# A gated cross-attention and expert kernel: VectorE's step in another order, weights loaded at other steps, the last inverses spread by matrix products

## The chip, the cores and the metric

The kernel runs on one core of a Trainium2 chip. The metric is the time of one execution on the device in microseconds, as the median of several runs. The engines are named as in the profile: PE (TensorE), DVE (VectorE), ACT (ScalarE), POOL (GpSimd), and SP, whose queue carries most transfers. Each takes its instructions in order; semaphores order the engines among each other.

## The reference, cut to what matters

```python
x = x + tanh(g_xattn) * attention(layernorm(x), ctx)      # 32 batches of 128 rows, D = 256, 16 heads of 16, causal
# attention: q, k, v projections with biases; softmax(q k / 4 + mask) v; dense projection with bias
h = layernorm(x)                                          # 4096 rows
e = argmax(h @ router_w);  w = max of softmax(h @ router_w)          # 14 experts
x = x + tanh(g_ffn) * w * (gelu(h @ w1[e] + b1[e]) @ w2[e] + b2[e])  # F = 512
```

## The kernel before

**Attention** is a software pipeline over 32 batches. Every engine runs `step(t)` for t = 0 to 34: twelve steps written out, a loop of 4 times 4 steps (t = 12 to 27), and seven written out again. In step t different batches stand at different stages. With b = t - 3, c = t - 4, d = t - 6 and f = t - 7, a step does this:

- PE: `scores(b)` into banks 0 to 3, `dense(d)` (needs DVE's normalised rows), values, keys, `attend(c)`, queries, `turn_maxima(b)` (needs DVE's `split(b)`), on every second step `ranks(f)`, `transpose_rows`, then `key_scores(b)` (the scores once more, transposed, with the row maxima subtracted).
- DVE: `normalise(d)`, the four `maxima` of b (one for each bank), `split(b)` (the maxima as three bf16 parts), `residual(d)`, `row_stats` and `row_moments` (the second layernorm), `normed` (the first), and the routing: `choose` finds the expert of two batches, `rank_copy` and `close_route` their places. Routing is done for pairs, so `rank_copy` and `close_route` stand in even steps and `choose` in odd ones.
- POOL: masked keys, `rstd`, the biased residual, `guarded_rows` to `finish_logits` (the router's logits, after DVE's moments), `merge(c)`, and a scatter of names.
- ACT: exponentials, evictions, and loads of the down weights W2 of the 14 experts.

**The softmax's inverses** go by DMA. `attend` gives the sums of the exponentials spread over partitions; `keep_heads` copies them; SP's `move_sums` gathers them into a small tile (two transfers), DVE takes the `reciprocal`, SP's `store_inverses` writes them to memory (two transfers) and `spread_inverses` reads them back, each repeated to its head's 16 columns. `normalise` multiplies by that. SP's steps run about two ahead of the others, and each transfer's wait holds up all that is behind it on SP. For batches 30 and 31 there was another way: `spread_sums` (PE, by a 0/1 matrix that POOL built) and `reciprocal_wide` over all 256 columns.

**The experts** follow: tokens sorted by expert fill 25 full slots of 128 and 14 mixed ones; the first ten slots take tokens of the first 24 batches only, so that they can start while the last batches are finished. `up_in`, `up` and `down` are PE's parts of a slot, `norm`, `up` and `result` DVE's.

## Time and profile before

| | |
|---|---|
| median of 3 runs | 521.1 us (520.55 to 524.45) |
| the profiled execution | 517.12 us, its span 515.3 us |
| busy share of the span | PE 89%, DVE 62%, POOL 57%, ACT 46% |
| granted TensorE clock, mean | 0.968 |

The profile is of one execution. "Idle before, releaser" names what ended the idle time of an engine. Matmuls are pipelined, and their ends are modelled.

### The profile page before, as it was taken

The numbers are of one execution on the slowest core, as the hardware profiler recorded it, in microseconds if no ns is written. First come the engines' busy times: TensorE is split into PE (matmuls) and PEld (weight loads), VectorE is DVE, ScalarE is ACT, GpSimd is POOL, SyncE is SP. The second block draws the span as 40 slices with busy tenths as digits, with TensorE's granted clock in tenths as the row PEclk, the third lists the DMA queues.
The fourth block names the chain that finished last, engine by engine and source line by source line (L and its number), as shares of the span: only waits on it lengthen the run. The fifth ranks groups of instructions, "written<-read, shape, count | busy, mean of one in ns | idle before, by whom it ended". The sixth has DMA issues, their size and how long they took to land.

```text
span 515.3 us, 18700 instructions
## 1 busy us (share of the span) xinstructions
PE 458.9 (89%) x6295; PEld 364.3 (71%) x6295; DVE 320.3 (62%) x1077; ACT 236.1 (46%) x714; POOL 292.5 (57%) x545
## 2 busy tenths in 40 slices
PE   7798898889999999999989996778779999999992
PEld 4687786768778777877877774677669999555551
DVE  2447576667878777787876875647335643555540
ACT  3166644646666656556665552503213232234440
POOL 5255645567676677666767754526565565444322
PEclk9899988999999999999999998879999999999997
DMA  8125645344131231232132015767679888798600
GB/s 254 61 61 179 219 150 170 129 140 107 56 109 58 61 96 53 73 93 73 53 87 57 26 34 156 245 223 204 191 211 325 287 237 271 244 317 252 194 15 6
DMA packets 52304, 74.41 MB, mean 144 GB/s; under 512 B 21002, under 2 KB 39696, under 8 KB 52241
## 3 DMA queue, kind: packets, MB, share of 16 engines
q1 hardware_dynamic: 37072, 33.36, 21.3%
q10 hardware_dynamic: 10160, 30.23, 18.3%
q0 software_dynamic: 5008, 10.01, 6.9%
q8 instruction: 36, 0.59, 0.5%
q14 instruction: 28, 0.22, 0.2%
HBM read 64.00 MB, written 10.24 MB: 144 GB/s over the span
## 4 chain that ended last, share of the span: by engine, by line
PE 64%; DVE 12%; DMA 7%; issue 6%; SPq 4%; POOL 2%; another core or an unknown queue 2%; ACT 1%; DVEq 0%; POOLq 0%
PE bank L1582 7%; PE bank L1590 7%; PE bank L1754 6%; PE bank L1774 6%; PE bank L1689 5%; PE bank L1625 5%; PE bank L1604 5%; PE bank L1666 4%; DVE negmax L1235 4%; PE bank L1705 4%; PE bank L1795 3%; DMA sums<-arena 3%; DMA inverse_rows_of<-inverses 2%; PE bank L1684 2%
## 5 line engine op out<-in xcount | busy, mean ns | idle before, releaser
L1235 DVE TENSOR_REDUCE negmax<-bank 128x4 f32<-128x512 f32 x128 | 81.3, 675 | 26.4 <-PE bank L1666 26.0
L932 ACT ACTIVATE arena<-bank 128x512 f32<-128x512 f32 x128 | 66.1, 603 | 51.1 <-PE bank L1695 47.9
L697 POOL DMA_INDIRECT out<-g_out,g_name x39 | 39.0, 1000 | 61.8 <-DVE g_name L1190 48.3
L1774 PE MATMUL bank<-arena 128*128 128x128 f32 x512 | 71.9, 284 | 0.9 <-DMA arena<-wk 0.9
L1774 PEld LDWEIGHTS bank<-arena 128*128 128x128 f32 x512 | 65.8, 194 | 9.7 <-issue 6.4
L890 ACT ACTIVATE hid_t<-bank,w_ring 128x128 f32<-128x128 f32 x100 | 28.5, 369 | 75.8 <-PE bank L1582 49.4
L1582 PE MATMUL bank<-g_xt,w_ring 128*128 128x128 f32 x400 | 52.0, 286 | 8.9 <-DVE g_xt L1178 7.9
L676 POOL TENSOR_TENSOR arena<-arena,C 128x256 f32<-128x256 f32 x64 | 39.5, 639 | 33.3 <-PE bank L1695 30.6
L1582 PEld LDWEIGHTS bank<-g_xt,w_ring 128*128 128x128 f32 x400 | 49.6, 201 | 10.5 <-issue 10.1
L1201 DVE SCALAR_TENSOR_TENSOR g_out<-bank,g_name,g_out 128x256 f32<-128x256 f32 x39 | 18.8, 483 | 60.6 <-PE bank L1590 29.4
L1754 PE MATMUL bank<-arena 128*128 128x270 f32 x128 | 39.2, 430 | 10.1 <-DVE arena L1265 6.3
L1590 PE MATMUL bank<-W,hid_t 128*128 x200 | 47.9, 383 | 0.0
L688 POOL DMA_INDIRECT g_rows<-token_rows,fetch_idx x39 | 39.2, 1006 | 11.5 <-issue 7.1
L667 POOL DMA_INDIRECT token_names<-name,pos x32 | 34.5, 1077 | 15.1 <-issue 6.3
L1689 PE MATMUL bank<-arena 32*128 32x128 f32 x1024 | 41.7, 288 | 1.1 <-issue 0.5
L1666 PE MATMUL bank<-arena 32*128 32x256 f32 x512 | 38.6, 390 | 0.9 <-issue 0.9
L1590 PEld LDWEIGHTS bank<-W,hid_t 128*128 128x128 f32 x200 | 36.5, 193 | 4.0
L1754 PEld LDWEIGHTS bank<-arena 128*128 128x128 f32 x128 | 22.8, 197 | 23.4 <-ACT arena L932 8.5
L784 POOL TENSOR_TENSOR arena<-arena 128x256 f32<-128x256 f32 x32 | 23.4, 731 | 25.1 <-DVE rows L1285 19.1
L713 POOL TENSOR_TENSOR arena<-arena 128x256 f32<-128x256 f32 x32 | 23.4, 730 | 24.9 <-ACT arena L945 24.8
L1689 PEld LDWEIGHTS bank<-arena 32*128 32x128 f32 x1024 | 35.7, 195 | 2.6 <-issue 2.6
L915 ACT ACTIVATE hid_t<-bank,w_ring 128x64 f32<-128x64 f32 x56 | 18.3, 327 | 36.8 <-PE bank L1614 19.1
(192 smaller groups left out, 1001.6 us busy)
## 6 DMA issues: line engine op xcount, KB each, us to landing
w_ring<-w1b ACTq DMA_DIRECT2D x20, 642.0 KB
w_ring<-w1b ACTq DMA_DIRECT2D x14, 514.0 KB
W<-w ACTq DMA_DIRECT2D x14, 512.0 KB, 4.9
arena<-w1b SPq DMA_DIRECT2D x14, 512.0 KB, 9.0
token_rows<-rows SPq DMA_DIRECT2D x32, 129.0 KB, 4.4
arena<-x SPq DMA_DIRECT2D x32, 128.0 KB
w_ring<-xt SPq DMA_DIRECT2D x8, 512.0 KB, 4.8
arena<-ctxt SPq DMA_DIRECT2D x31, 128.0 KB, 2.6
```

The costliest lines, as they stand in the source:

```text
L667: pool.indirect_dma_start(out=token_names, out_offset=bass.IndirectOffsetOnAxis(ap=pos[:, b.slot:b.slot + 1], axis=0), in_=name[:, b.slot, ...
L676: ins = pool.tensor_tensor(k_masked[:, n.par, ch, :, :], k_t[:, ch, :].rearrange("p (o s) -> p o s", o=1).to_broadcast([P, HT, P]), const( ...
L688: pool.indirect_dma_start(out=g_rows[:, r, :], out_offset=None, in_=source, in_offset=bass.IndirectOffsetOnAxis(ap=fetch_idx[:, r:r + 1], ...
L697: pool.indirect_dma_start(out=out_rows, out_offset=bass.IndirectOffsetOnAxis(ap=g_name[:, r, 0:1], axis=0), in_=g_out[:, r, :], in_offset= ...
L932: act.activation(probs_t[:, q, :, :].rearrange("p v s -> p (v s)"), bank[4 + q][:, :], ACT.Exp).then_inc(probs_ready, 1)
L1235: dve.tensor_reduce(negmax[:, b.par, q * HQ:(q + 1) * HQ], bank[q][:, :].rearrange("p (v k) -> p v k", v=HQ), axis=AX_X, op=ALU.max, negat ...
L1582: ins = pe.matmul(hid_bank[r][:, f * P:(f + 1) * P], w_ring[:, r, at:at + P], g_xt[:, RING[r], ch, :], start=(ch == 0), stop=(ch == DC - 1))
L1590: ins = pe.matmul(y_bank[r][:, 0:D], hid_t[:, RING[r], ch, :], W2[:, bass.ds(ex, 1), ch, :].rearrange("p e n -> p (e n)"), start=(ch == 0) ...
L1666: ins = pe.matmul(bank[q][:, ch * HT * P:(ch + 1) * HT * P], q_t[rt, b.par, ch, :], k_masked[rt, b.par, ch, :, :].rearrange("p v k -> p (v ...
L1689: pe.matmul(bank[4 + q][:, v * P:(v + 1) * P], k_masked[rt, b.par, v // HT, v % HT, :], q_t[rt, b.par, v // HT, :], start=False, stop=False)
L1754: ins = pe.matmul(at[:, 0:WIDE], attn_t[:, ch * P:(ch + 1) * P], wd_sb[:, ch, :], start=(ch == 0), stop=(ch == DC - 1))
L1774: ins = pe.matmul(at[:, half_ * P:(half_ + 1) * P], w[:, ch, half_ * P:(half_ + 1) * P], src[:, ch, :], start=(ch == 0), stop=(ch == DC - 1))
```

## The change

On DVE the step is written in another order: `reciprocal`, then `choose` or `close_route`, come directly after `normalise`; the four maxima and `split` follow without a break; `normed`, `residual` and the statistics come behind them. `choose` moves from the end of step t - 1 to the start of step t, `close_route` from step t - 1 to the start of step t, and `reciprocal` from before `normalise` to after it. In the first step with scores (t = 3) `fold_gate` and `widen_router` also come behind the split. The 14 loads of W2 stood two at a time in steps 5 to 11 and now stand one at a time in steps 4 to 11, 12, 16, 20, 24, 28 and 30. The load of the transposed x (512 KB every fourth step) is two halves in two steps. Batches 29, 30 and 31 get their inverses from `gather_sums` (PE turns the sums so that a partition is a row), `reciprocal_last` (16 columns, then a copy to 256) and `spread_inverses` (PE turns them back); the copy of batch 29's sums by SP and its way through memory are gone, as are POOL's 0/1 matrix and `reciprocal_wide`.

```diff
             def step(t):                                   # VectorE
+                if c.ok() and not ending:
+                    reciprocal(c)
+                if f.ok() and f.par == 1:
+                    choose(f)
+                if g.ok() and g.par == 1:
+                    close_route(g)
                 if b.ok():
-                    for q in range(QUADS // 2):
+                    for q in range(QUADS):
+                        if ending and q == QUADS - 1:
+                            reciprocal_last(late, bank[5])
                         maxima(b, q)
+                    split(b)
...
-                    for q in range(QUADS // 2, QUADS):
-                        maxima(b, q)
-                    split(b)
...
-                if e.ok() and e.par == 1:
-                    choose(e)
-                if c.ok() and not (t.static and t.n == 34):
-                    reciprocal(c)
...
+            def reciprocal_last(c, at):
+                dve.wait_ge(sums_spread, 2 * c.n - 57)
+                wait(dve, inverses_stored, 29 * 32)
+                link(dve.reciprocal(inverses[:, :], at[:, 0:H]))
+                dve.tensor_copy(wide_inverses.rearrange("p (h r) -> p h r", h=H),
+                                inverses[:, :].rearrange("p (h o) -> p h o", o=1).to_broadcast([P, H, DH])
+                                ).then_inc(inverses_ready, 1)
...
+            def gather_sums(c, at):                        # TensorE
+                pe.wait_ge(sums_kept, c.n + 1)
+                for e_ in range(HT):
+                    source = (1 - e_) * DH
+                    for g in range(DC):
+                        ins = pe.matmul(at[:, g * HG + e_:(g + 1) * HG:HT], with_sums[:, e_, g * P:(g + 1) * P],
+                                        ident[:, source:P:VB], start=True, stop=True)
+                ins.then_inc(sums_spread, 1)
+
+            def spread_inverses(c, at):
+                pe.wait_ge(inverses_ready, c.n + 1)
+                for g in range(DC):
+                    ins = pe.matmul(at[:, g * P:(g + 1) * P], wide_inverses[:, g * P:(g + 1) * P], ident,
+                                    start=True, stop=True)
+                ins.then_inc(sums_spread, 1)
...
-                if t.static and 5 <= t.n < 12:             # ScalarE
-                    for e in (2 * (t.n - 5), 2 * (t.n - 5) + 1):
-                        act.dma_start(W2[:, e, :, :].rearrange("p c n -> p (c n)"), w2[e]).then_inc(experts_loaded, 16)
+                if t.static and 4 <= t.n < 12:
+                    load_down(t.n - 4)
+                if not t.static and t.k == 0:
+                    load_down(t.i + 5)
+                if t.static and t.n in (28, 30):
+                    load_down(t.n // 2 - 2)
```

DVE in step 10, one of those in which the routing of a pair is chosen next, before (from `normalise` to the third instruction of `split`; `negmax` are the maxima):

```order
L1265 TENSOR_TENSOR arena<-arena 128x256
L1235 TENSOR_REDUCE negmax<-bank 128x4 x2
L1285 TENSOR_TENSOR rows<-bank,arena 128x256
L1289 TENSOR_TENSOR summed<-bank,x_logits 128x14
L1388 BN_STATS stats<-rows 128x6
L1257 TENSOR_SCALAR arena<-arena,moments,rstd 128x256
L1394 BN_AGGR rows<-stats 128x2
L1235 TENSOR_REDUCE negmax<-bank 128x4 x2
L1246 CAST max_parts<-negmax 128x4x4
L1248 TENSOR_TENSOR max_rest<-negmax,max_parts 128x16
L1250 CAST max_parts<-max_rest 128x4x4
L1252 TENSOR_TENSOR max_parts<-max_rest,max_parts 128x4x4
```

and the same step now, from `normalise` on:

```order
L1266 TENSOR_TENSOR arena<-arena 128x256
L1328 RECIPROCAL inverses<-sums 128x16
L1372 TENSOR_REDUCE route_max<-logits 128x2
L1375 TENSOR_TENSOR route_eq<-logits,route_max 128x28
L1376 TENSOR_TENSOR shifted<-logits,route_max 128x28
L1378 TENSOR_TENSOR route_order<-route_eq,C 128x28
L1382 TENSOR_REDUCE route_pick<-route_order 128x2
L1385 TENSOR_TENSOR onehot<-route_order,route_pick 128x28
L1236 TENSOR_REDUCE negmax<-bank 128x4 x4
L1247 CAST max_parts<-negmax 128x4x4
L1249 TENSOR_TENSOR max_rest<-negmax,max_parts 128x16
L1251 CAST max_parts<-max_rest 128x4x4
```

The five instructions between the two pairs of maxima are behind the split now, and seven that stood at the end of the step before are ahead of the maxima.

PE in the last step, 34, from `dense(28)` to the first transpose of an expert slot, before (L1714 is `spread_sums`, L1705 `attend(30)`, the second L1754 `dense(29)`):

```order
L1754 MATMUL bank<-arena 128x270 x2
L1705 MATMUL bank<-arena 32x128 x16
L1714 MATMUL bank<-arena,other_half 128x256 x2
L1676 MATMUL bank<-unit_bf,max_parts 128x128
L1742 MATMUL bank<-onehot,C 128x28
L1744 MATMUL bank<-onehot,ones_bf 128x14
L1746 MATMUL bank<-seen,ones_bf 128x14 x2
L1754 MATMUL bank<-arena 128x270 x2
L1684 MATMUL bank<-C 128x4x32 x16
L1689 MATMUL bank<-arena 128x128 x16
L1695 MATMUL bank<-max_turned,C 128x128 x16
L1569 MATMUL bank<-C,g_xn 128x128 x2
```

and now (L1722 is `gather_sums`, L1730 `spread_inverses`, L1770 `dense`):

```order
L1770 MATMUL bank<-arena 128x270 x2
L1722 MATMUL bank<-C,arena 128x4 x4
L1711 MATMUL bank<-arena 32x128 x16
L1730 MATMUL bank<-C,arena 128x128 x2
L1682 MATMUL bank<-unit_bf,max_parts 128x128
L1758 MATMUL bank<-onehot,C 128x28
L1760 MATMUL bank<-onehot,ones_bf 128x14
L1762 MATMUL bank<-seen,ones_bf 128x14 x2
L1722 MATMUL bank<-C,arena 128x4 x4
L1770 MATMUL bank<-arena 128x270 x2
L1730 MATMUL bank<-C,arena 128x128 x2
L1575 MATMUL bank<-C,g_xn 128x128 x2
```

Batch 29's and batch 30's turns stand around `attend` and `dense(29)`, and the first slot's transpose stands ahead of the key scores of batch 31.

## Rows read from the trace of the kernel before

**Rows 1.** Busy time by stretch: us, busy (instructions), PEclk, DMA share, GB/s.
```profile
61.11:124.27 63.16, 55.60 (x992) 45.70 (x981) 41.58 (x151) 33.08 (x93) 36.15 (x76) 0.95 0.48 152
124.27:252.56 128.29, 121.35 (x2264) 100.66 (x2254) 101.31 (x351) 77.71 (x217) 88.27 (x182) 1.00 0.25 72
...
309.50:345.00 35.50, 24.54 (x257) 19.88 (x246) 20.04 (x70) 11.68 (x30) 15.01 (x28) 0.86 0.69 224
```

**Rows 2.** Whom PE waited for, whole span: us, times, longest.
```profile
PE bank L1676 <- DVE max_parts L1252: 12.0, 11, 3.4
...
PE bank L1754 <- DVE arena L1265: 6.3, 5, 2.1
```

**Rows 3.** PE in time, steps 22 and 23: start, us, instruction, idle before.
```profile
197.74 1.10 PE L1666 MATMUL bank<-arena 32*128 32x256 f32 x16
...
202.64 1.16 PE L1774 MATMUL bank<-arena 128*128 128x128 f32 x8
204.67 0.23 PE L1676 MATMUL bank<-unit_bf,max_parts 128*128 128x128 bf16 x1 [0.87 <-DVE max_parts L1252]
...
207.61 1.13 PE L1666 MATMUL bank<-arena 32*128 32x256 f32 x14
...
216.17 1.09 PE L1666 MATMUL bank<-arena 32*128 32x256 f32 x16
```

**Rows 4.** DVE in time, step 22: maxima, moments, end of the split.
```profile
199.63 1.29 DVE L1235 TENSOR_REDUCE negmax<-bank 128x4 f32<-128x512 f32 x2 [1.18 <-PE bank L1666]
...
202.42 0.17 DVE L1394 BATCH_NORM_AGGREGATE rows<-stats 128x2 f32<-128x6 f32 x1
...
204.42 0.19 DVE L1252 TENSOR_TENSOR max_parts<-max_rest,max_parts 128x16 bf16<-128x16 f32 x1
```

**Rows 5.** DVE in time, step 3, between its two pairs of maxima.
```profile
19.63 0.72 DVE L1257 TENSOR_SCALAR arena<-arena,moments,rstd 128x256 f32<-128x256 f32 x1 [2.67 <-POOL rstd L654]
```

**Rows 6.** DVE and SP's queue in time, steps 8 and 9.
```profile
63.58 0.25 DVE L1324 RECIPROCAL inverses<-sums 128x16 f32<-128x16 f32 x1 [2.65 <-DMA sums<-arena]
...
74.00 1.16 SPq L481 DMA_DIRECT2D inverse_rows_of<-inverses  x2
...
79.47 0.61 SPq L488 DMA_DIRECT2D arena<-inverse_rows_of  x1
```

**Rows 7.** SP's queue in time, step 23.
```profile
207.76 1.18 SPq L481 DMA_DIRECT2D inverse_rows_of<-inverses  x2
...
210.53 0.61 SPq L488 DMA_DIRECT2D arena<-inverse_rows_of  x1
```

**Rows 8.** The chain that ended last, step 34: one transfer, start and us.
```profile
315.52 2.76 DMA arena<-inverse_rows_of
```

**Rows 9.** POOL in time, steps 22 and 23.
```profile
204.32 0.34 POOL L735 TENSOR_SCALAR logits<-centred,rows 128x14 f32<-128x14 f32 x1 [0.27 <-ACT arena L945]
...
207.79 1.17 POOL L676 TENSOR_TENSOR arena<-arena,C 128x256 f32<-128x256 f32 x2 [1.19 <-PE bank L1695]
...
214.36 0.77 POOL L713 TENSOR_TENSOR arena<-arena 128x256 f32<-128x256 f32 x1 [0.82 <-ACT arena L945]
```

**Rows 10.** DVE in time, step 23: first and last of `choose`'s six instructions.
```profile
214.16 0.15 DVE L1368 TENSOR_REDUCE route_max<-logits 128x2 f32<-128x28 f32 x1
...
215.62 0.19 DVE L1381 TENSOR_TENSOR onehot<-route_order,route_pick 128x28 bf16<-128x28 f32 x1
```

**Rows 11.** One line of DVE, 140 to 235 us: count, ns min/median/max.
```profile
L1372 DVE TENSOR_TENSOR shifted<-logits,route_max x6: 194/460/720, 140.9 to 233.7; 128x28 f32<-128x28 f32 x6
```

**Rows 12.** DVE and PE in time, step 34 and behind it.
```profile
318.84 1.76 DVE L1271 RECIPROCAL arena<-bank 128x256 f32<-128x256 f32 x1
318.89 2.17 PE L1754 MATMUL bank<-arena 128*128 128x270 f32 x4 [3.29 <-DVE rank_at L1330]
...
324.50 0.42 DVE L1178 COPY g_xt<-bank 128x256 f32<-128x256 f32 x1 [0.88 <-PE bank L1569]
...
335.31 3.60 PE L1582 MATMUL bank<-g_xt,w_ring 128*128 128x128 f32 x16 [2.52 <-DVE g_xt L1178]
```

**Rows 13.** Whom DVE waited for between 345 and 390 us.
```profile
DVE g_out L1201 <- remote: 5.5, 2, 2.9
```

More of the change, by code:

```diff
@@ L261, in flamingo_kernel @@
         inverse_wide = part(D)
-        tail_inverse = part(D)
+        wide_inverses = part(D)
         attn_t = part(D)
@@ L532, in step @@
                         load_xt(t.round)
+                    if t.k % GROUP == 3 and not (t.static and t.n < GROUP):
+                        load_half_xt(t.round, 1)
                 b = t.back(8)
@@ L549, in _ @@
             load_xt(0)
+            load_half_xt(0, 1)
             run_steps(sp, step)
@@ L562, in _ @@
             inverses_of(batch(28))
-            move_sums(batch(29))
             for r in range(4):
@@ L568, in _ @@
             load_names(1, 1)
-            store_inverses(batch(29))
             store(batch(27))
-            spread_inverses(batch(29))
             load_names(2, 2)
@@ L1396, in step @@
             def step(t):
-                a, a1, b, c, d, e, f = (t.back(k) for k in (0, 1, 3, 4, 6, 6, 7))
+                a, a1, b, c, d, f, g = (t.back(k) for k in (0, 1, 3, 5, 6, 7, 8))
+                ending = t.static and t.n == 34
                 late = batch(29)
@@ L1414, in step @@
                     normed(a1)
+                if ending:
+                    normalise_last(late, bank[5])
+                    rank_copy(f)
+                if d.ok():
+                    residual(d)
+                if ending:
+                    reciprocal_last(batch(30), bank[0])
+                if d.ok():
+                    row_stats(d)
+                if ending:
+                    norm(0, 0)
                 if d.ok():
                     row_moments(d)
-                if b.ok():
-                    for q in range(QUADS // 2, QUADS):
-                        maxima(b, q)
-                    split(b)
-                if b.static and b.n == 0:
-                    widen_router()
-                if t.static and t.n == 34:
-                    normalise(late)
                 if t.static and t.n == 31:
@@ L1427, in step @@
                     early_tiles(1)
-                if f.ok() and f.par == 1:
+                if f.ok() and f.par == 1 and not ending:
                     rank_copy(f)
-                if t.static and t.n == 34:
-                    reciprocal_wide(0, bank[0])
                 if b.static and b.n == 0:
@@ L1445, in step @@
                     early_tiles(3)
-                if t.static and t.n == 34:
-                    residual(late, bank[2])
-                    row_stats(late)
                 if t.static and t.n == 32:
@@ L1455, in step @@
                     early_tiles(6)
-                if f.ok() and f.par == 1:
-                    close_route(f)
-                if t.static and t.n == 32:
-                    early_tiles(7)
-                if t.static and t.n == 34:
-                    row_moments(late)
                 if a.ok():
@@ L1466, in step @@
                     dve.bn_aggr(moments[:, a.slot, :], stats[:, a.slot, :]).then_inc(moments_ready, 1)
-                if e.ok() and e.par == 1:
-                    choose(e)
-                if c.ok() and not (t.static and t.n == 34):
-                    reciprocal(c)
+                if t.static and t.n == 32:
+                    early_tiles(7)
+                if ending:
+                    normalise_last(batch(30), bank[0])
+                    up(0, 0)
+                    residual(late, bank[2])
+                    row_stats(late)
+                    close_route(f)
+                    row_moments(late)
             dve.memset(t_one, 1.0)
@@ L1478, in _ @@
             last = batch(B - 1)
-            norm(0, 0)
-            normalise_last(batch(30))
-            up(0, 0)
             norm(1, 1)
@@ L1489, in _ @@
             norm(2, 2)
-            reciprocal_wide(1, bank[6])
-            normalise_last(last)
+            reciprocal_last(last, bank[6])
+            normalise_last(last, bank[6])
             up(2, 2)
@@ L1857, in step @@
                     project_keys(a1, c)
+                if t.static and t.n == 34:
+                    pe.wait_ge(probs_ready, c.n * QUADS + 3)
+                    gather_sums(batch(29), bank[5])
                 if c.ok():
@@ L1868, in step @@
                 if t.static and t.n == 34:
-                    pe.wait_ge(setup_pool, 4 + HT)
-                    pe.wait_ge(max_ready, b.n * QUADS + 1)
-                    spread_sums(c, bank[0])
+                    spread_inverses(batch(29), bank[5])
                 if b.ok():
@@ L1891, in step @@
                 if t.static and t.n == 34:
+                    gather_sums(c, bank[0])
                     pe.wait_ge(rank_copied, f.n + 1)
                     dense(batch(29), bank[2])
+                    spread_inverses(c, bank[0])
+                    up_in(0, 0)
                 if a1.ok():
@@ L1923, in _ @@
             last = batch(B - 1)
-            pe.wait_ge(rank_copied, 28)
-            up_in(0, 0)
+            pe.wait_ge(attn_ready, 31)
+            up(0, 0)
+            up_in(1, 1)
             pe.wait_ge(probs_ready, last.n * QUADS + 1)
             dense(batch(30))
-            pe.wait_ge(inverses_ready, B - 1)
-            up(0, 0)
             pe.wait_ge(probs_ready, B * QUADS)
             attend(last, bank[5])
-            up_in(1, 1)
             up(1, 1)
-            spread_sums(last, bank[6])
+            gather_sums(last, bank[6])
             up_in(2, 2)
+            spread_inverses(last, bank[6])
             pe.wait_ge(experts_loaded, 16 * E)
```

45 lines of the change are left out of this document (16 added, 29 removed).

## The prediction

> **What bounds the kernel now.** I read the table by stretch first, then the list of whom PE waited for, then single steps engine by engine, and last the tail behind step 34. In the loop's steady stretch PE is busy 121.35 of 128.29 us at the full clock, DVE only 100.66 [rows 1]. The stretch is 14 steps, so 9.16 us each; the reader should see that PE sets the pace there, and that what can still be won in it is about 7 us in all. The 63.16 us ahead of it are six steps, 10.5 us each: PE is busy 55.60, its clock is 0.95, and the DMA share is twice as high, 0.48 against 0.25 [rows 1]. In the last stretch PE is busy only 24.54 of 35.50 us and the clock stands at 0.86 [rows 1]. So there are three places with room: single waits of PE all along the loop, the stretch in which W2 is loaded, and the tail of the attention.
>
> The waits have names. PE waited 12.0 us for DVE's `split`, in 11 waits of which the longest is 3.4; 6.3 us for the normalised rows [rows 2]; and 3.29 us once in step 34, ahead of `dense` [rows 12]. In step 22 one sees how: queries end at 203.80 (202.64 + 1.16), `turn_maxima` starts 0.87 us later because `split` ended at 204.61 [rows 3, 4]. DVE did five other instructions between its two pairs of maxima. An odd step has no such wait: step 22 takes 9.87 us (197.74 to 207.61), step 23 8.56 (to 216.17) [rows 3].
>
> **The change, part by part.** The profiled execution took 517.12 us, the median of the runs is 521.1; I make the sum against 517.1 and multiply by 521.1/517.1 at the end.
>
> *Maxima and split in one run.* Four maxima are 2 × 1.29 = 2.6 us, and `split`, four instructions of about 0.2 each, 0.8 [rows 4]. From the start at 199.63 this ends at 203.0, 0.8 us ahead of the end of the queries: the wait of an even step goes, and DVE may start its maxima up to 0.8 us later before PE notices. What is late next is PE itself. Step 3 has the longest wait, 3.4 us: there `normed` stood 2.67 us between the pairs of maxima for POOL's `rstd`, behind `fold_gate` [rows 5], and all that moves behind the split. I take 3.0 of 3.4, since the folding then comes later and delays the first keys' route to the next step. The other ten waits are 12.0 - 3.4 = 8.6 us; I take 6.3, since the next part eats some. Together -9.3; the bounds are -4 (a third stays won) and -14 (all 12.0, and 2 of the waits for normalised rows).
>
> *What stands ahead of the maxima now.* `choose` has to wait for POOL's logits, which wait for the moments. Behind four maxima, split and the 1.7 us of instructions that stood between the pairs (199.63 + 1.29 to the moments' end at 202.59 [rows 4]), the moments end 3.4 + 1.7 = 5.1 us after the maxima began. POOL took from 202.59 to 204.66 for the logits, 2.1 us [rows 4, 9], and `choose` itself from 214.16 to 215.81, 1.65 [rows 10]. The next maxima can start 5.1 + 2.1 + 1.65 = 8.8 us after the last ones, where PE's odd step takes 8.56 [rows 3]. That is 0.2 to 0.3 us late, inside the 0.8 us of slack, and behind it an even step of about 9 us follows, where `close_route` has no fresh logits to wait for. So I cost it at 0 beyond the 2.3 us that I kept back above; if the cover fails, it is paid in each of the 12 steps with `choose`, at 0.3 to 0.5 us, up to 5.
>
> The piece of `choose` that varies is `shifted`: 194 to 720 ns for one shape, median 460 [rows 11]. In step 23 it took the long value beside POOL's `merge`, which ran from 214.36 to 215.13 [rows 9]. At the head of a step it would stand beside the two masked keys instead, 1.17 us at 207.79 in step 23 [rows 9]. Held by each of them, `choose` would be up to 0.5 us longer in 12 steps, +6 on the sum (504.3, in the median 508); with the median of 460, which its 1.65 us hold already, nothing changes. I take nothing, for the masked keys end near where `choose` begins.
>
> The Trainium skill (SBUF — State Buffer, section "SBUF: two separate sides") says that a VectorE operation with two SBUF inputs and a GpSimd operation contend for one shared pair of ports, which the first holds for its whole instruction. The spread of `shifted` agrees with it.
>
> *`reciprocal` behind `normalise`.* The way of the inverses is now a loop through DVE: `reciprocal` 0.25 [rows 6], store to read-back, landing, `normalise` in the next step, then the next `reciprocal`. In the quiet stretch the store goes out at 207.76 and the read-back at 210.53, 2.77 us [rows 7]; landing takes 2.76 [rows 8]; with 0.25 and about 0.4 for `normalise` that is 6.2 against a step of 9.16. Beside W2's loads store to read-back was 74.00 to 79.47, 5.5 us [rows 6]; were landing longer by half as much again (estimate: 2.76 + 1.4), the loop would be 5.5 + 4.2 + 0.65 = 10.3, longer than a step. I cost it at 0, as the loads are thinned out; if that cover is gone, see the second rival.
>
> *W2 spread evenly.* Six steps in 63.16 us would take 6 × 9.16 = 55.0 at the steady pace: an excess of 8.2. Part of it is visible: in step 8 `reciprocal` stood 2.65 us for the sums, ahead of `normalise` and the maxima [rows 6], and PE's 6.3 us for normalised rows lie mostly here [rows 2]. With one load in a step instead of two, and six of fourteen moved behind step 11, I take -6 of the 8.2. The bounds are -2 (one load in a step still stalls the small transfers) and -8.2. The later steps have a DMA share of 0.25 [rows 1], so a single load every fourth step has room; I cost it at 0. The halves of x's load likewise.
>
> *The tail.* In step 34 `normalise(29)` no longer waits for the read-back (2.76 us [rows 8]); `gather_sums` and `spread_inverses` (six short groups of products for each batch, estimate 0.5 to 1 us) stand in its place, and `reciprocal_wide`, 1.76 us, twice, becomes a reciprocal of 16 columns (0.25 [rows 6]) and a copy to 256 (nearest row: 0.42 [rows 12]), 1.1 less each. PE's 3.29 us of waiting shrinks to about 1. After that wait PE ran `dense` at half speed, and the stretch lost 35.50 × 0.14 = 5.0 us to the clock [rows 1, 12]. Against this stands that `merge(30)` and the expert names get no earlier by all of this, and that PE still waits before the first slots: 2.52 us before `up` at 335.31, which then took 3.60 at a low clock [rows 12]. Walking through the steps I find the key scores of batch 31 some 2.8 us earlier and the second `up` 1.9 us, and give half of the clock's rest on top: -3.5. Bounds: 0 and -7 (wait 2.3 and clock 4.7).
>
> *The start of the experts* is unchanged: DVE waits there for writes through memory, 5.5 us in two waits [rows 13]. They may land differently: 0, bounds ±3. From there to the end PE is the bound and nothing is edited.
>
> Sum: -9.3 - 6 - 3.5 = -18.8. 517.1 - 18.8 = 498.3, times 521.1/517.1 (1.0077) = **502 us**.
>
> **The rivals.**
>
> *DVE's step becomes the bound.* If `choose` starts later than worked out (POOL's chain of 2.1 us is the shortest that I saw) or the reciprocal waits at the head, the loop's steps gain nothing: the 6.3 us of the ten waits go, and half of W2's 6, since the stall at the head of DVE's step stays. -3.0 - 3 - 3.5 = -9.5: 507.6, in the median 511.5. For it: 8.8 against 8.56. Against: 28 us of idle DVE in the steady stretch [rows 1]. Chance 0.20.
>
> *The inverses' loop is longer than a step.* This is the case on the slower side. Each `normalise` would wait for its read-back, with the four maxima and PE's `dense` behind it. It decides where the loop passes about 9.1 us; the quiet 6.2 lies well below, the loaded 10.3 above. If the spread loads keep the transfers slow throughout, 24 steps pay 10.3 - 9.16 = 1.14 each, +27, less 6.5 at start and tail: 517.1 + 20.5 = 537.6, in the median 542. It needs the DMA share of 0.48 to last through the loop, against which the quiet 0.25 speaks. Chance 0.05.
>
> *The tail's gain is lost.* PE reaches the experts sooner, and waits there for tokens and names that come through memory [rows 13]: 498.3 + 3.5 = 501.8, median 506. Chance 0.20.
>
> *The loads only move their stalls*, so that the change does not do what it says: half of -6 is won, and six later loads cost about 1 us each in the steps that they fall into: 498.3 + 3 + 6 = 507.3, median 511. Chance 0.12.
>
> **How the numbers follow.** The forecast has 0.43. The range runs from the sum with the better end of its largest term and of W2's (-14 - 8.2 - 3.5 = -25.7: 491.4, in the median 495; a little of the start's ±3 makes 493) to the rivals at 511 to 511.5 with as little on top, 513. It leaves out the slow case and the outermost sums. One per cent, about what a measurement of this kernel can tell from no change, is 5.2 us: faster means below 515.9. Only the slow rival and the coincidence of all poor bounds (-4 - 2 - 0 + 5) miss that: faster 0.88, same 0.07, slower 0.05.
>
> **What would show it.** Right: PE's wait for `split` falls from 12.0 to below 4 us, an even step to about 9.0; the six steps of the second stretch take 55 to 58 us with a clock near 1.00; step 3 is shorter by 3; in step 34 PE's longest wait is about 1 us, the clock of the last stretch above 0.9. Wrong: `choose` or `reciprocal` with idle time ahead of it at the head of DVE's steps, and PE waiting for `split` in the odd or even steps as before (first rival); `normalise` behind a DMA in every step (second); PE idle as long as before between step 34 and the full slots (third); PE waits beside each W2 load in steps 12 to 30 (fourth). The forecast is wrong as a whole if POOL's chain, not DVE's or PE's, sets the step: its moments come 2 us later in each step now, and I have covered that only by the slack of one step.

## Result and the profile after

The change takes 498.66 us in the median of ten runs (491.51 to 502.77), where the kernel before takes 520.83 on the same chip: a ratio of 0.957, interval 0.951 to 0.963. The forecast was 502. The profiled execution of the changed kernel took 503.28 us, its span 500.4; it is one of the longer ones, 4.6 us above the median, as the one of before was 3.7 below its own. So the two profiles differ by 13.8 us and the medians by 22.2, and both numbers have to be explained. The ratios in this document leave slow executions out and the medians do not, so a ratio is not the quotient of two medians given here.

The busy time by stretch, cut at the starts of the scores of steps 3, 8, 14, 28 and 34 (us, then busy and instructions of PE, PEld, DVE, ACT, POOL, then PEclk, DMA share, GB/s); rows two and three answer to [rows 1]:

```profile
12.99:61.23 48.24, 42.68 (x788) 36.49 (x779) 26.80 (x79) 23.91 (x68) 21.66 (x42) 0.93 0.36 106
61.23:115.98 54.75, 52.19 (x992) 43.81 (x983) 43.88 (x151) 33.33 (x93) 35.37 (x75) 0.97 0.44 133
115.98:237.39 121.41, 116.52 (x2264) 97.92 (x2256) 100.70 (x351) 75.95 (x217) 89.33 (x184) 1.00 0.32 92
237.39:293.49 56.10, 51.07 (x986) 42.62 (x978) 43.67 (x162) 32.00 (x91) 39.14 (x81) 0.97 0.27 74
293.49:500.40 206.91, 178.94 (x1302) 136.25 (x1291) 99.18 (x328) 64.22 (x233) 100.67 (x144) 0.95 0.69 210
```

The six steps of W2's loads went from 63.16 to 54.75 us and the fourteen quiet ones from 128.29 to 121.41, 8.67 each. The steps ahead of them took 48.26 before and take 48.24 now, and the stretch behind step 34 took 205.8 and takes 206.9. In these two profiles, all that was won was won between steps 8 and 33.

For whom PE waited, whole span (us, times, longest), to be read beside [rows 2]:

```profile
PE bank L1588 <- DVE g_xt L1179: 9.9, 6, 3.0
PE bank L1682 <- DVE max_parts L1253: 6.6, 8, 1.5
PE bank L1575 <- DVE g_xn L1185: 5.5, 3, 2.2
PE bank L1833 <- DVE arena L1258: 3.4, 5, 1.6
PE bank L1770 <- DVE arena L1266: 2.8, 1, 2.8
```

The wait for `split` fell from 12.0 to 6.6 us, in the fourteen quiet steps from 5.2 to 0.8. The waits for normalised rows, 6.3 us in five places before, are one of 2.8, in step 6. What leads the list now belongs to the experts' start.

The wait for `split` is not all that changed in the quiet steps. Here are that wait and the key scores (L1689, now L1695) in those steps, first before, then now:

```profile
PE bank L1676 <- DVE max_parts L1252: 5.2, 7, 0.9
L1689 PE MATMUL bank<-arena 32*128 32x128 f32 x448 | 19.2, 280 | 0.7 <-issue 0.2
```

```profile
PE bank L1682 <- DVE max_parts L1253: 0.8, 1, 0.8
PE bank L1833 <- DVE arena L1258: 1.8, 4, 0.5
L1695 PE MATMUL bank<-arena 32*128 32x128 f32 x448 | 15.8, 277 | 0.0
```

PE's idle time there fell only from 6.9 to 4.9 us, since small new waits came in, 1.8 us for `normed` (L1833) and 1.0 for ACT. The other 4.8 of the 6.9 us won are busy time of the same 2264 products; the key scores, which stand behind the split, occupy 15.8 us instead of 19.2.

Steps 22 and 23 and the start of 24, PE and then DVE, in place of [rows 3, 4]:

```profile
184.76 1.10 PE L1672 MATMUL bank<-arena 32*128 32x256 f32 x16
...
189.68 1.16 PE L1790 MATMUL bank<-arena 128*128 128x128 f32 x8
190.67 0.22 PE L1682 MATMUL bank<-unit_bf,max_parts 128*128 128x128 bf16 x1
193.57 1.10 PE L1672 MATMUL bank<-arena 32*128 32x256 f32 x16
...
202.15 1.09 PE L1672 MATMUL bank<-arena 32*128 32x256 f32 x16
```

```profile
187.00 2.48 DVE L1236 TENSOR_REDUCE negmax<-bank 128x4 f32<-128x512 f32 x4
189.51 0.41 DVE L1247 CAST max_parts<-negmax 128x16 bf16<-128x16 f32 x1
...
190.37 0.17 DVE L1253 TENSOR_TENSOR max_parts<-max_rest,max_parts 128x16 bf16<-128x16 f32 x1
...
202.64 0.18 DVE L1372 TENSOR_REDUCE route_max<-logits 128x2 f32<-128x28 f32 x1 [0.48 <-POOL logits L739]
202.86 0.49 DVE L1375 TENSOR_TENSOR route_eq<-logits,route_max 128x28 f32<-128x28 f32 x1
```

The even step takes 8.81 us and the odd one 8.58. Before, they took 9.72 and 8.71: the row at 207.61 in [rows 3] holds only 14 of the 16 score products and the first two started at 207.46, so the prediction's 9.87 and 8.56 are off by 0.15. `split` ends at 190.54, 0.13 us ahead of the turn, which no longer waits. In the next even step `choose` waits 0.48 us for POOL's logits, as the working had it: DVE's step has become nearly as long as PE's, and PE hardly feels it yet.

### The profile page after: what moved, and what is told of

It reads as the page before. It is cut to its first block, busy times and chain, and to the rows that moved or that the text cites. A ratio compares the mean times of both kernels' runs of the same rounds, so it can differ in the third digit from the quotient of the medians.

```text
span 500.4 us, 18771 instructions
## 1 busy us (share of the span) xinstructions
PE 452.7 (90%) x6323; PEld 363.6 (73%) x6323; DVE 317.7 (63%) x1080; ACT 234.0 (47%) x714; POOL 292.8 (59%) x542
## 3 DMA queue, kind: packets, MB, share of 16 engines
q10 hardware_dynamic: 10160, 30.23, 19.2%
## 4 chain that ended last, share of the span: by engine, by line
PE 36%; issue 14%; DVE 14%; POOL 13%; DMA 12%; SPq 5%; another core or an unknown queue 3%; POOLq 1%; ACT 1%; DVEq 1%; ACTq 0%
PE bank L1588 8%; PE bank L1596 7%; PE bank L1631 5%; PE bank L1610 5%; DMA inverse_rows_of<-inverses 4%; DVE negmax L1236 4%; DMA sums<-arena 4%; POOL arena L680 3%; DMA arena<-inverse_rows_of 3%; POOL arena L778 3%; POOL token_names L671 2%; PE bank L1620 2%; PE bank L1575 2%; POOL rstd L658 2%
## 5 line engine op out<-in xcount | busy, mean ns | idle before, releaser
L1236 DVE TENSOR_REDUCE negmax<-bank 128x4 f32<-128x512 f32 x128 | 79.2, 679 | 9.6 <-PE bank L1672 6.9
L1790 PEld LDWEIGHTS bank<-arena 128*128 128x128 f32 x512 | 64.6, 191 | 9.7 <-issue 5.2
L778 POOL TENSOR_TENSOR arena<-arena 128x256 f32<-128x256 f32 x32 | 23.4, 731 | 63.1 <-DVE rows L1289 54.6
L1588 PEld LDWEIGHTS bank<-g_xt,w_ring 128*128 128x128 f32 x400 | 50.2, 203 | 12.6 <-issue 12.4
L1202 DVE SCALAR_TENSOR_TENSOR g_out<-bank,g_name,g_out 128x256 f32<-128x256 f32 x39 | 18.8, 483 | 62.1 <-PE bank L1596 27.3
L680 POOL TENSOR_TENSOR arena<-arena,C 128x256 f32<-128x256 f32 x64 | 38.2, 625 | 7.4 <-PE bank L1701 4.9
L1770 PE MATMUL bank<-arena 128*128 128x270 f32 x128 | 37.4, 414 | 2.8 <-DVE arena L1266 2.8
L1695 PE MATMUL bank<-arena 32*128 32x128 f32 x1024 | 38.8, 291 | 0.0
L1672 PE MATMUL bank<-arena 32*128 32x256 f32 x512 | 35.5, 391 | 0.0
L1711 PE MATMUL bank<-arena 128*32 128x128 f32 x1024 | 35.1, 276 | 0.3 <-issue 0.3
L976 ACT ACTIVATE arena<-bank,arena 128x128 f32<-128x128 f32 x64 | 20.0, 363 | 31.7 <-POOL arena L680 26.3
L1695 PEld LDWEIGHTS bank<-arena 32*128 32x128 f32 x1024 | 34.2, 200 | 0.0
```

What stands on the lines that cost most here:

```text
L680: ins = pool.tensor_tensor(k_masked[:, n.par, ch, :, :], k_t[:, ch, :].rearrange("p (o s) -> p o s", o=1).to_broadcast([P, HT, P]), const( ...
L778: pool.tensor_tensor(x_biased[:, a2.slot, :], x_in[:, a2.slot, :], resid_bias, ALU.add).then_inc(x_used, 1)
L1236: dve.tensor_reduce(negmax[:, b.par, q * HQ:(q + 1) * HQ], bank[q][:, :].rearrange("p (v k) -> p v k", v=HQ), axis=AX_X, op=ALU.max, negat ...
L1588: ins = pe.matmul(hid_bank[r][:, f * P:(f + 1) * P], w_ring[:, r, at:at + P], g_xt[:, RING[r], ch, :], start=(ch == 0), stop=(ch == DC - 1))
L1695: pe.matmul(bank[4 + q][:, v * P:(v + 1) * P], k_masked[rt, b.par, v // HT, v % HT, :], q_t[rt, b.par, v // HT, :], start=False, stop=False)
L1770: ins = pe.matmul(at[:, 0:WIDE], attn_t[:, ch * P:(ch + 1) * P], wd_sb[:, ch, :], start=(ch == 0), stop=(ch == DC - 1))
```

## Experiments

Each kernel was run beside the kernel before on one chip; the kernels of one group share a chip, and the base differs between chips (531.1, 521.4 and 519.5 us). The lengths of stretches come from one profile each ("both" is `order_loads`, "loads7" is `loads_from_7`; "again" and "third" are further profiles of the same kernel):

```
scores of steps     before  again | after  again  third | order  loads  both | routing recipr. loads7
 3 to  8             48.26  54.75 | 48.24  48.47  48.43 | 51.52  55.19  47.89 |  47.61   53.16  45.61
 8 to 14             63.16  63.71 | 54.75  55.72  53.20 | 61.32  58.21  54.50 |  58.12   61.85  52.84
14 to 28            128.29 128.61 |121.41 123.29 122.01 |123.22 128.90 123.06 | 130.33  120.51 124.87
28 to 34             56.94  57.37 | 56.10  56.90  50.97 | 54.14  58.62  54.55 |  54.85   59.69  53.62
34 to the end       205.80 204.49 |206.91 204.68 206.52 |203.94 203.78 204.10 | 206.48  206.71 208.21
```

**First group: the parts alone.** `order_only` writes VectorE's step as the change does and leaves the rest:

```diff
+                if c.ok() and not ending:
+                    reciprocal(c)
+                if f.ok() and f.par == 1:
+                    choose(f)
+                if g.ok() and g.par == 1:
+                    close_route(g)
                 if b.ok():
-                    for q in range(QUADS // 2):
+                    for q in range(QUADS):
                         maxima(b, q)
+                    split(b)
...
+                if t.static and t.n == 33:
+                    reciprocal(late)
```

> The kernel before with VectorE's new order of the step alone; W2's loads, x's loads and the last inverses as before (batch 29's reciprocal stays at the end of step 33). Theory, the terms of the sum act side by side: about 9 us less than before (ratio 0.980 to 0.987), PE's wait for split below 7 us of 12. Rival, the thinned loads are the condition of the new order: beside two loads in a step the inverses' way through memory is longer than a step, normalise waits for the read-back in steps 6 to 13, and 0 to 3 us are left of the gain (ratio 0.994 to 1.00).

Measured: 508.8 us, ratio 0.965 (0.959 to 0.972).

`loads_only` spreads W2's and x's loads and leaves the rest:

```diff
-                if t.static and 5 <= t.n < 12:
-                    for e in (2 * (t.n - 5), 2 * (t.n - 5) + 1):
...
+                if t.static and 4 <= t.n < 12:
+                    load_down(t.n - 4)
+                if not t.static and t.k == 0:
+                    load_down(t.i + 5)
+                if t.static and t.n in (28, 30):
+                    load_down(t.n // 2 - 2)
```

> The kernel before with W2's loads one in a step over steps 4 to 30 and x's load in halves alone. Theory, the terms act side by side: 6 to 8 us less (ratio 0.984 to 0.988), nearly all between the scores of step 8 and of step 14 (63.2 us before, 55 to 57 expected). Rival, the loads only move their stalls: 1 us more in each of the six steps that now hold a late load, so the stretch from step 14 to 28 (128.3 us before) grows to 133 and the whole gains 0 to 2 us.

Measured: 521.3 us, ratio 0.984 (0.973 to 0.995).

`order_loads` has both edits and the old way of the last inverses.

> Order and loads together, the last three inverses as before. Theory, the tail's gain is lost at the start of the experts: the same time as the whole change, within 2 us of it (499 to 501). Rival, the tail is worth its forecast of 3.5 us: 502 or more. The step lengths up to step 33 should be those of the whole change (about 8.7 us in the loop).

Measured: 504.9 us, ratio 0.956 (0.948 to 0.965). It is within 2 us of the whole change on this slower chip; the absolute times expected were missed.

`after_again` is the whole change.

> The whole change once more, for a second profile and on the same chip as its parts: 495 to 501 us, ratio 0.951 to 0.963. The first profiled execution was 4.6 us over the median of its runs; if that is an accident of the experts' part, the stretch behind the scores of step 34 (206.9 us there) is 202 to 204 here, and the steps up to 34 are as they were, within 1 us.

Measured: 505.9 us, ratio 0.958 (0.950 to 0.966). The ratio is as expected; the stretch behind step 34 is 204.7 us, not 202 to 204, and the quiet stretch 1.9 us longer than in the first profile, not within 1.

The order is worth 3.5% and the loads 1.6% (0.5 to 2.7), together as much as the whole change; the last inverses' new way adds nothing that can be seen, though an interval of nearly 1% on either side would not show 3.5 us. The order did more than the 9 us that I expected. Against the first profile of before it gives 5.1 us in the quiet steps, as forecast, only 1.8 in the loads' stretch, and steps 3 to 7 lie between the two profiles of before. Its span is 8.0 us shorter than that of the first profile of before and 14.6 shorter than that of the second (`before_again`, below); where the rest of its 18 us comes from stays open, since before has no profile on that chip. The loads alone take 5.0 us off that stretch, both together 8.7 (54.50). Here is that stretch in `order_only`, and then in `loads_only`:

```profile
64.68:126.00 61.32, 52.38 (x992) 43.76 (x983) 41.57 (x151) 33.21 (x93) 36.38 (x79) 0.97 0.49 155
```

```profile
68.19:126.40 58.21, 52.75 (x991) 43.49 (x982) 41.45 (x151) 33.13 (x94) 35.93 (x76) 1.00 0.40 125
```

PE is busy 52.4 and 52.8 us in the two; with the DMA share at 0.49 the new order still stalls 9 us there. For whom DVE waited in `order_only` between 34 and 135 us:

```profile
DVE arena L1265 <- DMA arena<-inverse_rows_of: 18.0, 5, 5.9
```

So the mechanism of that run's rival, and of the prediction's second one, is at work beside two loads in a step: `normalise` waits for the read-back of the inverses (7.4 us in the same window of the whole change). It stays in that stretch, and the price that both rivals gave it was not paid. The quiet stretch of `loads_only`, which holds three of the six late loads, is 128.90 against 128.29, and steps 28 to 33 with two of them 58.62 against 56.94: 2.3 us for five, half of what the rival asks; against the second profile of before it is 1.5.

**Second group: the order taken apart.** `before_again` is the kernel before.

> The kernel before once more, for a second profile on the chip of the kernels beside it. Ratio 1.00. If the first profile was typical, steps 8 to 13 take 62 to 64 us, steps 14 to 27 128 to 129, steps 28 to 33 57; if the loads' stretch differs from one execution to the next, that stretch and steps 5 to 7 differ by several us and the rest agrees within 1.

Measured: 522.8 us, ratio 1.003 (0.999 to 1.007). Its two stretches ahead of the quiet one:

```profile
12.97:67.72 54.75, 44.49 (x788) 37.86 (x779) 28.81 (x84) 24.13 (x68) 23.94 (x48) 0.91 0.35 103
67.72:131.43 63.71, 54.57 (x992) 44.99 (x982) 41.60 (x151) 33.07 (x93) 36.01 (x76) 0.95 0.47 151
```

Steps 3 to 7 took 54.75 us here and 48.26 in the first profile: step 7 alone 13.88 instead of 8.13. What it waited for:

```profile
58.29 0.26 DVE L1324 RECIPROCAL inverses<-sums 128x16 f32<-128x16 f32 x1 [6.09 <-DMA sums<-arena]
```

`reciprocal` stood ahead of `normalise` and held it up. Of the four profiles of kernels with that order (before twice, `loads_only`, `reciprocal_back`) three have steps 3 to 7 at 53.2 to 55.2 us; the profile on which the prediction rests is the one that has not. With `reciprocal` behind and one load in a step, they take 45.3 to 48.5 us in every profile.

`routing_back` puts `choose` and `close_route` back to the end of a step:

```diff
-                if f.ok() and f.par == 1:
-                    choose(f)
-                if g.ok() and g.par == 1:
-                    close_route(g)
...
+                if f.ok() and f.par == 1 and not ending:
+                    close_route(f)
...
+                if e.ok() and e.par == 1:
+                    choose(e)
```

> The whole change, but choose and close_route stand at the end of a step again, ahead of normalise. Theory, the routing's place is what pays for the unbroken maxima: the moments now end 5.1 us behind the first maximum, the logits 2.1 later and choose 1.65 later, so normalise would come some 9.3 us behind the maxima where PE's dense wants it after 7.8; PE waits about 1.5 us for it in each of the 14 pairs and the whole change loses 10 to 20 us. Rival, DVE's idle time hides it: within 2 us of the whole change.

Measured: 513.6 us, ratio 0.990 (0.980 to 1.000). PE's longest sum of waits there, and `choose`'s:

```profile
PE bank L1770 <- DVE arena L1266: 18.7, 14, 2.8
DVE route_max L1372 <- POOL logits L739: 14.7, 14, 1.4
```

With the routing back at the end of a step, three quarters of the gain are lost: `choose` waits for logits that are now late, `normalise` is behind it, and PE's `dense` waits 1.3 us for it on the mean, 14 times in the whole span and 7 times in the quiet stretch. That stretch is 130.33 us, longer than before. My theory holds and its rival falls.

`reciprocal_back` puts `reciprocal` back to the end of a step, ahead of the next `normalise`:

```diff
-                if c.ok() and not ending:
-                    reciprocal(c)
...
+                r = t.back(4)
+                if r.ok() and not (t.static and t.n >= 33):
+                    reciprocal(r)
```

> The whole change, but reciprocal stands at the end of a step again, ahead of the next normalise. Theory, with the loads thinned out the sums are there in time and its place is worth nothing: within 2 us of the whole change, and step 6 shorter by up to 1 us. Rival, reciprocal's wait for the sums was what held normalise and the maxima up in the loads' stretch: steps 8 to 13 grow from 54.7 to 57 or more, and the whole change loses 3 to 6 us.

Measured: 509.3 us, ratio 0.977 (0.969 to 0.985); the profiled execution, from which its stretches come, is 7.6 us longer than that median. For whom PE waited there over the whole span, and then for whom DVE waited between 34 and 135 us:

```profile
PE bank L1771 <- DVE arena L1266: 17.9, 13, 3.9
```

```profile
DVE inverses L1328 <- DMA sums<-arena: 21.5, 8, 7.0
```

My theory fell and the rival stands, at about twice its price: 2% more than the whole change by the ratios (0.977 against 0.957), some 10 us, and 12.6 us more than `loads_from_7` on the same chip. With `reciprocal` first, every late arrival of the sums holds up a `normalise` that needs none of them, and PE behind it. In the quiet stretch, where the sums are there in time, this order is no worse (120.51).

`loads_from_7` begins W2's loads three steps later:

```diff
-                if t.static and 4 <= t.n < 12:
-                    load_down(t.n - 4)
+                if t.static and 7 <= t.n < 12:
+                    load_down(t.n - 7)
                 if not t.static and t.k == 0:
-                    load_down(t.i + 5)
-                if t.static and t.n in (28, 30):
-                    load_down(t.n // 2 - 2)
+                    load_down(t.i + t.i - 1)
+                if not t.static and t.k == 2:
+                    load_down(t.i + t.i)
+                if t.static and t.n == 28:
+                    load_down(13)
```

> The whole change, but W2's loads begin in step 7 instead of step 4 (one in steps 7 to 11, one every second step from 12 to 26, one in step 28). Theory, the early loads lengthen the way of the first batch's inverses: step 6, 11.0 us in the whole change with 2.85 us of PE waiting for the normalised rows, falls to 8.5 to 9.0, and the whole gains about 2 us. Rival, the first writes of the names and rows by POOL and the loads of x do it: step 6 stays at 10.5 to 11, no gain.

Measured: 496.7 us, ratio 0.953 (0.944 to 0.962). Step 6 fell from 11.02 us to 8.79; the quiet stretch, which now holds seven loads, is 124.87 instead of 121.4 to 123.3. First the changed kernel, SP's queue and then DVE, and behind it the same two of `loads_from_7`:

```profile
34.54 1.28 SPq L485 DMA_DIRECT2D inverse_rows_of<-inverses  x2
41.71 0.62 SPq L492 DMA_DIRECT2D arena<-inverse_rows_of  x1
...
45.40 0.43 DVE L1266 TENSOR_TENSOR arena<-arena 128x256 f32<-128x256 f32 x1 [4.26 <-DMA arena<-inverse_rows_of]
```

```profile
34.46 1.16 SPq L485 DMA_DIRECT2D inverse_rows_of<-inverses  x2
40.13 0.62 SPq L492 DMA_DIRECT2D arena<-inverse_rows_of  x1
...
42.89 0.63 DVE L1268 TENSOR_TENSOR arena<-arena 128x256 f32<-128x256 f32 x1 [1.84 <-DMA arena<-inverse_rows_of]
```

Store to read-back of the first batch took 7.2 us in the changed kernel and 5.7 without W2 beside it; in a quiet step it is 2.8 [rows 7]. The 2.9 us by which the change lengthens step 6 give back what the shorter steps 3 and 5 had won. My theory holds for step 6; that the whole is 2 us faster is not shown, as the difference of 2 us lies inside the intervals.

**Third group: the start of the experts.** `copies_first` moves two of DVE's copies:

```diff
             norm(1, 1)
+            up(1, 1)
             residual(batch(30))
...
             choose(batch(29))
-            up(1, 1)
...
             norm(3, 3)
+            up(3, 3)
             rank_copy(batch(29), bank[5])
...
             result(0, 0)
-            up(3, 3)
```

> The whole change, but behind the attention VectorE copies the turned tokens of slots 1 and 3 for PE directly after it has normalised them, ahead of the routing of the last pairs (slot 1's copy stood behind choose(29), slot 3's behind the first result). Theory, the tail's gain is lost because PE waits for these copies, 2.0 us for slot 1's and 3.0 for slot 3's, and then runs at half clock: both waits go, slot 3's up starts about 29 us behind the scores of step 34 instead of 34.6 to 36.6, and the whole takes 4 to 6 us less. Rival, the rows that POOL fetches through memory come no earlier, and PE waits for the next slot's rows instead: slot 3's up still starts at 33 or later, 0 to 2 us less.

Measured: 496.6 us, ratio 0.957 (0.952 to 0.962).

`copies_loads7` is this with W2's loads from step 7 on.

> Both edits that the runs point to on the whole change: W2's loads from step 7 on and the two copies first. If both theories hold, the gains add: 2 to 3 us at step 6 and 4 to 6 us behind step 34, 491 to 495 us where the whole change takes 499. If the copies only move the wait, 496 to 498.

Measured: 498.4 us, ratio 0.959 (0.954 to 0.964). In its profile, of an execution of 491.3 us, both gains are there (step 6 takes 8.23 us, the stretch behind step 34 199.5), but the median has neither.

`tail_before7` is `order_loads` with W2's loads from step 7 on.

> Order and loads of the change with the last three inverses as in the kernel before, W2's loads from step 7 on. Theory, the tail's new way is worth nothing by itself: within 2 us of loads_from_7 (ratio about 0.953), up to slot 3's up the same time behind the scores of step 34, within 2 us. Rival, it is worth 3.5 us: 3 to 4 us more than loads_from_7.

Measured: 495.5 us, ratio 0.957 (0.952 to 0.962). The time is as expected; but with the old tail slot 3's `up` starts 33.9 us behind the scores of step 34, and 36.7 in `loads_from_7` with the new one.

`after_third` is the whole change.

> The whole change on the chip of the three kernels beside it, the base for them: ratio 0.951 to 0.963. Its second idle stretch of VectorE in step 34 (2.7 and 3.5 us, ended by nothing that the profile names) is there again if it belongs to the longer code of that step.

Measured: 496.5 us, ratio 0.955 (0.950 to 0.960).

No version beats the change by more than the interval. The copies do what they should in their own profile: slot 3's `up` starts 32.2 us behind the scores of step 34 (36.7 in `after_third`), and the stretch to the end is 201.4 us instead of 206.5. Yet the medians are equal, as the rival had it. First `copies_first`, cut 36 us behind those scores, and then `after_third`:

```profile
288.59:325.00 36.41, 30.36 (x311) 26.10 (x299) 20.08 (x84) 12.91 (x34) 18.43 (x35) 0.86 0.70 215
325.00:490.00 165.00, 146.26 (x995) 107.77 (x994) 80.59 (x250) 51.15 (x199) 83.61 (x114) 0.98 0.70 215
```

```profile
287.48:324.00 36.52, 28.68 (x284) 24.94 (x270) 18.58 (x79) 11.88 (x30) 16.91 (x33) 0.81 0.68 214
324.00:494.00 170.00, 151.90 (x1021) 112.83 (x1021) 81.66 (x256) 52.29 (x203) 84.67 (x116) 0.98 0.68 209
```

This execution was also the shortest of the six and had the highest mean clock; by clock, the six took 492.6 us at 0.980, 494.3 at 0.974, 496.1 at 0.970, 501.8 at 0.971, 499.4 at 0.967 and 497.0 at 0.965. In `copies_loads7` the two executions with a mean clock of 0.977 and 0.982 took 491.3 and 493.9 us, and the four at 0.957 to 0.961 took 498.1 to 499.7. So the spread of the clock may hide what the copies win; that is open. The idle stretch of DVE in step 34, 2.7 and 3.5 us in two profiles of the change, is not there in the third, so it does not belong to the longer code as such.

## Why the prediction came out right, and where its steps missed

**Maxima and split in one run.** The ten waits behind the first one were to give 6.3 us; steps 14 to 33 gave 6.9 + 0.8 = 7.7 in the first pair of profiles. Here the working held for the step: the even step is 8.8 us (8.7 to 9.2 in the loop), and PE is the bound. The size came out by more than the waits that it was made of: only 2.0 us of the 6.9 are idle time, and 4.8 are products that occupy PE for a shorter time, which the sum did not contain. PE's busy time in the quiet steps is 116.4 us in `order_only` and 121.5 in `loads_only`, so this comes with VectorE's order; by which way is open, and the ends of the products are modelled. The wait for `split` over the span stayed at 6.6 where I expected less than 4; 3.7 of it lies in steps 31 to 34 (in step 31 `reciprocal` held the maxima up in turn, with 3.56 us for the sums) and 2.1 in the loads' stretch.

**The first steps' 3.0 us were not won.** Step 3 became 1.45 us shorter (13.75 against 15.20) and step 5 1.67, but step 6 2.9 longer, and steps 3 to 7 took 48.24 against 48.26. The step that failed is "I take 3.0 of 3.4". In step 3 itself PE waits 1.65 us for `normed` and 0.69 for `fold_gate`, which both stand behind the split now. And I asked what follows the split on DVE and POOL, not what PE would run into when it comes to step 6 sooner. It was the first batch's inverses, whose way through memory does not get shorter when PE does; `loads_from_7` shows that W2's load in steps 4 to 6, an edit that I had priced only for its good side, makes 1.5 of their 7.2 us.

**W2 spread evenly: -6 forecast, -8.4 measured, but not by the loads alone.** I named `reciprocal` ahead of `normalise` as part of that stretch's trouble [rows 6] and then costed its move at 0. The loads alone gave 5.0 us, the order alone 1.8, both 7.4 to 10.0 in four profiles; with the loads spread and only `reciprocal` put back, the stretch is 61.85 us again, in a long execution. The term, which stood for the loads alone, was 1 us too large for them, and the move that I had put at nothing gave the rest. Of the rival "the loads only move their stalls" a part is true: five late loads cost 2.3 us in `loads_only`, where it asked for one each and for half of the gain.

**The routing ahead of the maxima** cost nothing, as forecast, and the 8.8 us worked out for DVE's round is what the even and odd steps now take. `routing_back` shows what its old place would have cost: 7 to 9 us in the quiet steps (130.33 against 121.4 to 123.3), the rival of DVE as the bound, avoided by this part of the change.

**The tail: -3.5 forecast, nothing gained.** The step that failed is that PE would keep part of its lead among the experts, the second `up` 1.9 us earlier and half of the clock's rest on top. The second `up` starts 0.7 us earlier (19.47 us behind the scores instead of 20.19) and in `after_third` no earlier, the third 0.9 later, and the clock does not rise. PE's wait ahead of `dense(29)` went and the first slot's `up` starts 13.05 us behind the scores instead of 16.25. Then the lead is lost. DVE, then POOL, then PE's starts of `up` of slots 0 to 3 (compare the last row of [rows 12], 25.8 us behind the scores):

```profile
302.73 0.17 DVE L1398 BATCH_NORM_AGGREGATE rows<-stats 128x2 f32<-128x6 f32 x1
305.63 0.42 DVE L1282 TENSOR_TENSOR arena<-arena,bank 128x256 f32<-128x256 f32 x1 [2.73 <-issue]
...
304.82 0.72 POOL L717 TENSOR_TENSOR arena<-arena 128x256 f32<-128x256 f32 x1
...
306.54 2.02 PE L1588 MATMUL bank<-g_xt,w_ring 128*128 128x128 f32 x16 [1.73 <-DVE g_xt L1179]
312.96 2.93 PE L1588 MATMUL bank<-g_xt,w_ring 128*128 128x128 f32 x16 [2.04 <-DVE g_xt L1179]
320.23 3.75 PE L1588 MATMUL bank<-g_xt,w_ring 128*128 128x128 f32 x16 [0.94 <-DVE g_xt L1179]
330.10 2.99 PE L1588 MATMUL bank<-g_xt,w_ring 128*128 128x128 f32 x16 [3.05 <-DVE g_xt L1179]
```

The moments of batch 28 come 9.2 us behind the scores (302.73 - 293.49) instead of 3.4 (312.89 - 309.50). With the order and the loads alone they come at 5.7 (`order_loads`, `tail_before7`), so the new order makes 2.3 us of that and the new tail the rest. POOL's `merge(30)` stands behind them, ending at 305.54, and `normalise_last(30)` starts at once behind it. Slot 2's `up` starts 26.7 us behind the scores, 25.8 before, and runs 3.75 us at a granted clock of 0.50, the lower of the two levels (1.2 GHz). So the third rival is what happened, though by another wait than it named: PE waits for DVE's copies and POOL's merge, not first for names. The 35.5 us behind the scores of step 34 have 0.86 as before. The profiles even point the other way: the stretch behind these scores is 204.7 to 208.2 us in the six with the new tail and the copies where they were (206.6 on the mean), and 202.8 to 205.8 in the six with the old tail (204.1). In whole runs that loss of 2 to 3 us is not clear of noise.

**Why the medians moved more than the terms.** In the first pair of profiles the terms add to 0.0 - 8.4 - 6.9 - 0.8 + 1.1 = -15.0 us of span, 4 less than the -18.8 that I forecast; the medians say -22.2. Two things that the sum did not contain can make the difference. One is the stall of step 7, 6.5 us in `before_again`, which the first profile of before missed and none of the three profiles of the change has (48.2 to 48.5 for steps 3 to 7). How many executions of before have it is not known, as two were profiled. The other is that the first profile of the change is itself a long one: steps 28 to 33 take 56.1 us in it and 56.9 in `after_again`, but 51.0 in `after_third`, where `reciprocal` does not wait 3.56 us in step 31. Against `after_third` the first profile of before is 21.3 us longer. So the forecast of 502 beside a measured 498.7 is in part luck: the 6.5 us of the start and the tail were not won, and gains that the working did not contain stand in their place.

**The ports.** The long values have moved from `shifted` [rows 11] to what stands beside POOL now: `route_eq`, also with two inputs, took 186 ns in the median of the quiet steps before and 486 now, where `shifted` went from 460 to 204. At 202.86 it took 0.49 us, beside POOL's `merge` of 0.73 us from 202.58 on; both end at 203.3. The Trainium skill (SBUF — State Buffer, section "SBUF: two separate sides") has such an operation wait until the other engine's instruction ends; this case agrees, as the operation next to `merge` was held until `merge` ended, whichever it was.

## What to carry to other kernels

An engine that serves a bound engine should first do what that engine waits for, and put a wait for a slow transfer behind it: one instruction of 0.25 us on the wrong side of another was worth about 10 us here. Grouping work that is late pays only if what was between it finds a place where nobody waits, so move both and test them apart. And before summing terms, look at a second profile of the same kernel: a stall that one execution lacks can be larger than most terms.

## What the runs showed of the hardware that was not expected

- Two stores of 4 KB and the read-back behind them took 2.8 us from issue to issue in a quiet step [rows 7] and 7.2 us beside loads of 128 to 512 KB. The Trainium skill (DMA: Bandwidth & Descriptors, section "Latency and other measured facts") gives a memory latency of 0.2 us on the average and 2 us under high load; the direction agrees, and no run here separates it from the queues.
- The steps of one stretch were 6.5 us apart between two executions of one kernel, and the mean granted clock of an execution of `copies_loads7` lay between 0.957 and 0.982, with 499.7 us at the lowest and 491.3 and 493.9 at the two highest.
- Outside the span lie 1.8 to 1.9 us in the kernels with the old tail and 2.6 in the median with the new one (1.8 to 3.5). So about 0.8 us of what the tail costs is there; its cause is open.
